# One stage of two: messages of a graph network, their sums, and the stage behind them

**Profiler page.** How to read it: one execution, slowest core, us unless ns; L and a number is a source line. 1 busy time by engine, 2 the same in 40 slices (tenths; PEclk the granted TensorE clock), 3 DMA queues, 4 the chain that set the end, 5 groups by cost and what they waited for, 6 DMA issues and landing times. The chain is left out here.

```text
span 1724.5 us, 26873 instructions
## 1 busy us (share of the span) xinstructions
PE 1368.7 (79%) x8020; PEld 1171.3 (68%) x8020; DVE 1213.7 (70%) x3500; ACT 905.4 (53%) x1796; POOL 889.3 (52%) x865
## 2 busy tenths in 40 slices
PE   4566599999988799999979999964444459999941
PEld 3455488788877688888868888853333358888831
DVE  7257566655656577777758777857877669999873
ACT  3462234433434577777566666635665644444374
POOL 5770567777774678777552343302333533433226
PEclk8799699999999899999989999975666679999955
DMA  2000697777867676777664566448998733333113
GB/s 62 2 2 2 220 315 253 256 257 253 271 226 261 209 246 246 249 258 258 222 202 158 202 206 207 151 186 290 337 343 326 302 85 91 85 93 90 55 45 142
DMA packets 129803, 330.41 MB, mean 192 GB/s; under 512 B 33772, under 2 KB 66020, under 8 KB 126870
## 3 DMA queue, kind: packets, MB, share of 16 engines
q1 hardware_dynamic: 79766, 185.96, 30.7%
q0 software_dynamic: 49920, 143.05, 25.7%
HBM read 166.44 MB, written 166.95 MB: 193 GB/s over the span
## 5 line engine op out<-in xcount | busy, mean ns | idle before, releaser
L1048 PE MATMUL ps_b<-yhi,whi 128*128 128x492 f32 (+1 forms) x960 | 398.5, 415 | 19.7 <-ACT aggT L940 15.1
L1048 PE MATMUL ps_b<-ylo,whi 128*128 128x492 f32 (+1 forms) x960 | 379.6, 395 | 0.0
L1048 PE MATMUL ps_b<-yhi,wlo 128*128 128x492 f32 (+1 forms) x960 | 379.3, 395 | 0.0
L940 ACT COPY aggT<-ps_b 128x492 f32<-128x492 f32 (+1 forms) x240 | 137.9, 575 | 313.6 <-PE ps_b L1048 313.3
L858 DVE BATCH_NORM_STATS2 stat<-aggT 128x6 f32<-128x492 f32 (+1 forms) x240 | 162.1, 678 | 147.0 <-ACT aggT L940 146.9
L700 POOL DMA_INDIRECT rows<-rows_out,node_at x160 | 187.3, 1170 | 108.9 <-ACT rows_out L946 60.9
L1048 PEld LDWEIGHTS ps_b<-yhi,whi 128*128 128x128 f32 x960 | 186.0, 194 | 51.1 <-ACT aggT L940 15.5
L1048 PEld LDWEIGHTS ps_b<-yhi,wlo 128*128 128x128 f32 x960 | 184.9, 193 | 38.6
L1048 PEld LDWEIGHTS ps_b<-ylo,whi 128*128 128x128 f32 x960 | 186.1, 194 | 30.5 <-issue 0.5
L1176 POOL DMA_INDIRECT out<-fin_out,node_at x80 | 79.2, 991 | 185.1 <-DVE fin_out L1245 94.9
L707 POOL TENSOR_TENSOR X<-X,own_row 128x1016 f32<-128x1016 f32 x40 | 96.4, 2411 | 131.6 <-ACT X L924 131.3
(11 more groups left out here) (366 smaller groups left out, 3069.7 us busy)
## 6 DMA issues: line engine op xcount, KB each, us to landing
z<-aggT SPq DMA_DIRECT2D x30, 1016.0 KB, 5.5
z<-aggT SPq DMA_DIRECT2D x30, 984.0 KB, 8.4
x_rows<-R SPq DMA_DIRECT2D x80, 256.0 KB, 4.3
fin_xr<-x_rows SPq DMA_DIRECT2D x20, 1024.0 KB, 9.0
X<-z SPq DMA_DIRECT2D x20, 1016.0 KB, 8.2
X<-z SPq DMA_DIRECT2D x20, 984.0 KB, 7.7
x<-fin_x SPq DMA_DIRECT2D x10, 1024.0 KB, 10.7
fin_X<-z SPq DMA_DIRECT2D x10, 1016.0 KB, 14.1
```

What stands on the lines that cost most here:

```text
L940: nc.scalar.copy(f.aggT[t % 2][:, j, 0:cols(t)], f.ps_b[j % 2][:, 0:cols(t)]).then_inc(x["copied"], 1)
L1048: o = nc.tensor.matmul(f.ps_b[j % 2][:, 0:n], w[:, c, j * P:(j + 1) * P], y[g % 2][:, c, 0:n], start=(c == 0 and i == 0), stop=(c == C - 1 ...
```

**Starting point.**

| | us |
|---|---|
| time, median of 3 executions (1850.93 to 1864.98) | 1859.32 |
| the profiled execution's span | 1724.5 |
| TensorE busy, share of the span | 1368.7 (79%) |
| VectorE | 1213.7 (70%) |
| ScalarE | 905.4 (53%) |
| GpSimd | 889.3 (52%) |

**Reference program.**

```python
xs = x[:, :C] @ (W_in2f_s / np.sqrt(C))
xv = jnp.einsum('nci,cf->nfi', x[:, C:].reshape(n, C, 3), W_in2f_v) / np.sqrt(C)
sj = xs[idx_j]
vj = xv[idx_j]
Yv = Y1_SCALE * u
o0a = sj * Y0
o0b = jnp.einsum('efi,ei->ef', vj, Yv) / np.sqrt(3.0)
s2 = jnp.stack([o0a, o0b], axis=-1).reshape(e, 2 * F)
ova = sj[:, :, None] * Yv[:, None, :]
ovb = vj * Y0
v2 = jnp.stack([ova, ovb], axis=2)
...
W = (h @ Wf2 + bf2) * rcut_ij[:, None]
m_s = s2 * W[:, :2 * F]
m_v = (v2.reshape(e, 2 * F, 3) * W[:, 2 * F:4 * F, None]).reshape(e, 6 * F)
...
agg = jax.ops.segment_sum(x_ij, idx_i, num_segments=n)
S = agg[:, :2 * F] @ (W1_s / np.sqrt(2 * F))
V = jnp.einsum('nmi,mc->nci', agg[:, 2 * F:8 * F].reshape(n, 2 * F, 3), W1_v) / np.sqrt(2 * F)
S = shifted_softplus(S)
S = S @ (W2_s / np.sqrt(C))
V = jnp.einsum('nci,cd->ndi', V, W2_v) / np.sqrt(C)
return jnp.concatenate([S, V.reshape(n, 3 * C)], axis=1)
...
x = _layernorm(x + _L1_gnn_ref(x, src, dst, edge_attr_20, edge_weight, edge_attr_3, ...), axis=-1)
```

**Patch.**

`messages` and `touched` become one stage whose 57 turns and three ahead are all written out. Each edge's message is multiplied by the projection weights first, and the sums by `same` (which now also carries the edge's weight) are taken of the projected messages. Nothing is carried from tile to tile: the first and last rows of each tile's sums are set aside, and the runs that cross a border are completed in one extra tile, a row for each border, behind the loop. The dot product of a row and its edge's direction is taken ahead of the first weights. Softplus, last product, statistics, layer norm and scatter of a tile follow 5 to 16 turns behind its message in the same loop; the node's own row is added into `X` by the indirect DMA itself. The root of the layer norm is taken by Ln, Exp and one Newton step. The lines removed are those of the two functions above.

```diff
...
+def messages(m, k, l, x2_dram, out_dram, by_src, ends_dram):
...
+    T, E, A, C, DD, SV, S2 = l.ps[0], l.ps[1], l.ps[2], l.ps[3], l.ps[4:6], l.ps[6], l.ps[7]
+    x0T, part = E[:, 0:P], E[:, P:3 * P]
...
+    def each_turn(body):
+        for t in range(-3, ET + 17):
+            body(t)
...
+            for b in range(ET):
+                sp.wait_ge(s["v_out"], b + 1)
+                ge(sp, raw[b % 4], 32 * (b // 4))
+                for i, lane in enumerate((0, P - 1)):
+                    sp.dma_start(ends_dram[i, b:b + 1, :], l.X[b % RX][lane:lane + 1, P:D]).then_inc(raw[b % 4], 16)
...
+            def own(b):
+                pool.wait_ge(raw[b % 4], 32 * (b // 4 + 1))
+                pool.wait_ge(s["s2"], b + 1)
+                ge(pool, own_in[b % 4], 16 * (b // 4))
+                pool.indirect_dma_start(l.X[b % RX][:], None, out_dram,
+                                        bass.IndirectOffsetOnAxis(ap=l.src[:, b:b + 1], axis=0),
+                                        compute_op=ALU.add).then_inc(own_in[b % 4], 16)
+
+            def scatter(b):
+                pool.wait_ge(s["normed"], b + 1)
+                ge(pool, put[b % 4], 16 * (b // 4))
+                pool.indirect_dma_start(out_dram, bass.IndirectOffsetOnAxis(ap=l.row[:, b:b + 1], axis=0), l.X[b % RX][:], None,
+                                        bounds_check=m.N - 1, oob_is_err=False).then_inc(put[b % 4], 16)
+
             def body(t):
+                if has(t + RG):
+                    gather(t + RG)
+                if has(t - 8):
+                    own(t - 8)
+                if has(t - 16):
+                    scatter(t - 16)
...
+            def turn(b):
+                r = b % RG
+                pe.wait_ge(got[r], 16 * (b // RG + 1))
+                pe.wait_ge(s["dot"], 3 * (b + 1))
+                ge(pe, s["xT"], 2 * b)
+                nc.tensor.transpose(T[:, 0:P], l.dot[b % 2][:], k.ident[:])
+                v = l.G[r][:, P:D].rearrange("p (c i) -> p i c", i=3)
+                for i in range(3):
+                    nc.tensor.transpose(T[:, (i + 1) * P:(i + 2) * P], v[:, i, :], k.ident[:])
+                ge(pe, s["part"], b - 2)
+                nc.tensor.transpose(x0T, l.G[r][:, 0:P], k.ident[:]).then_inc(s["turned"], 1)
+
+            def maps(b):
+                q = b % 2
+                ge(pe, s["filt_in"], b)
+                for c in range(4):
+                    o = nc.tensor.matmul(A[:, c * P:(c + 1) * P], l.Wf2c[:, c, :], l.hT[:, tile(b)], start=True, stop=True)
+                o.then_inc(s["filt"], 1)
+                pe.wait_ge(s["xT"], 2 * (b + 1))
+                ge(pe, s["wide"], 3 * (b - 1))
+                nc.tensor.matmul(DD[q][:, 3 * P:4 * P], l.Ws[:], l.xT[q][:, 0, :], start=True, stop=True)
+                ge(pe, s["msg"], 4 * b)
+                nc.tensor.matmul(C[:], l.Wv[:], l.xT[q][:, 1:5, :].rearrange("p a b -> p (a b)"),
+                                 start=True, stop=True).then_inc(s["maps"], 1)
+
+            def sums(b):
+                q = b % 2
+                pe.wait_ge(s["same"], b + 1)
+                pe.wait_ge(s["part"], b + 1)
+                ge(pe, s["v_out"], b)
+                nc.tensor.matmul(SV[:, 0:P], l.part[q][:, 0:P], l.same[q][:], start=True, stop=True)
+                pe.wait_ge(s["wide"], 3 * (b + 1))
+                nc.tensor.matmul(SV[:, P:D], l.same[q][:], l.wide[q][:].rearrange("p a b -> p (a b)"),
+                                 start=True, stop=True).then_inc(s["sums"], 1)
+
+            def project(b):
+                q = b % 2
+                pe.wait_ge(s["msg"], 4 * (b + 1))
+                ge(pe, s["part"], b)
+                pe.wait_ge(s["xT"], 2 * min(b + 2, ET - 1) + 1)
+                for c in range(2):
+                    nc.tensor.matmul(part[:, 0:P], l.msg[q][:, c, :], l.W1s[:, c, :], start=(c == 0), stop=(c == 1))
+                nc.tensor.matmul(part[:, P:2 * P], l.msg[q][:, 2, :], l.Wvv[:, 0, :], start=True, stop=True).then_inc(s["proj"], 1)
+                for c in range(3):
+                    o = nc.tensor.matmul(DD[q][:, c * P:(c + 1) * P], l.msg[q][:, 3 + c, :], l.Wvv[:, 1, :], start=True, stop=True)
+                o.then_inc(s["proj"], 1)
+
+            def product(b):
+                g = b // GS
+                pe.wait_ge(s["soft"], g + 1)
+                ge(pe, s["s2"], b)
+                nc.tensor.matmul(S2[:, 0:P], l.soft[g % 2][:, tile(b % GS)], l.W2s[:], start=True, stop=True).then_inc(s["prod"], 1)
+
             def body(t):
+                if has(t + 2):
+                    turn(t + 2)
+                if has(t + 1):
+                    maps(t + 1)
+                if has(t - 1):
+                    sums(t - 1)
+                if has(t):
+                    project(t)
+                if has(t - 6):
+                    product(t - 6)
+            each_turn(body)
...
+            nc.tensor.transpose(T[0:ET, 0:P], l.sT[:].rearrange("p (t n) -> p t n", n=P)[:, :, P - 1], k.ident[:]).then_inc(s["b_ps"], 1)
...
+            def xT(b):
+                q = b % 2
+                act.wait_ge(s["turned"], b + 1)
+                ge(act, s["maps"], b - 1)
+                nc.scalar.copy(l.xT[q][:, 0, :], x0T).then_inc(s["xT"], 1)
+                nc.scalar.copy(l.xT[q][:, 1:5, :].rearrange("p a b -> p (a b)"), T[:]).then_inc(s["xT"], 1)
+
+            def split(b):
+                act.wait_ge(s["proj"], 2 * b + 1)
+                ge(act, s["sums"], b - 1)
+                ge(act, s["wide"], 3 * (b - 1))
+                nc.scalar.copy(l.part[b % 2][:], part).then_inc(s["part"], 1)
+            def leave(b):
+                act.wait_ge(s["sums"], b + 1)
+                nc.scalar.copy(l.sT[:, tile(b)], SV[:, 0:P]).then_inc(s["s_out"], 1)
+                ge(act, put[b % 4], 16 * ((b - RX) // 4 + 1))
+                nc.scalar.copy(l.X[b % RX][:, P:D].rearrange("p (d i) -> p d i", i=3),
+                               SV[:, P:D].rearrange("p (i d) -> p d i", i=3)).then_inc(s["v_out"], 1)
+
+            def softplus(g):
+                q = g % 2
+                act.wait_ge(s["s_out"], GS * (g + 1))
+                ge(act, s["soft"], g - 1)
+                nc.scalar.activation(l.mag[q][:], l.sT[:, wide(g)], ACT.Abs).then_inc(s["mag"], 1)
+                act.wait_ge(s["mag"], g + 1)
+                nc.scalar.activation(l.mag[q][:], l.mag[q][:], ACT.Exp, scale=-1.0).then_inc(s["exp"], 1)
+                act.wait_ge(s["exp"], g + 1)
+                nc.scalar.activation(l.mag[q][:], l.mag[q][:], ACT.Ln, scale=0.5, bias=l.half[:, 0:1]).then_inc(s["log"], 1)
+            def norm(b):
+                act.wait_ge(s["scale"], b // GS + 1)
+                nc.scalar.activation(l.X[b % RX][:], l.X[b % RX][:], ACT.Identity,
+                                     scale=l.rstd[:, b:b + 1], bias=l.nmr[:, b:b + 1]).then_inc(s["normed"], 1)
+
             def body(t):
+                if has(t - 1):
+                    split(t - 1)
+                if has(t + 2):
+                    xT(t + 2)
+                if has(t + 1):
+                    filt(t + 1)
+                if has(t - 7):
+                    second(t - 7)
+                if has(t - 15):
+                    norm(t - 15)
+                if has(t - 1):
+                    leave(t - 1)
+                if has(t - 1) and t % GS == 0:
+                    softplus(t // GS - 1)
+                if has(t - 11) and (t - 10) % GS == 0:
+                    roots((t - 10) // GS - 1)
+            each_turn(body)
+            act.wait_ge(s["b_ps"], 1)
...
+            def dot(b, i):
+                r, q = b % RG, b % 2
+                x = l.G[r][:, P:D].rearrange("p (c i) -> p i c", i=3)[:, i, :]
+                if i == 0:
+                    dve.wait_ge(got[r], 16 * (b // RG + 1))
+                    ge(dve, s["turned"], b - 1)
+                    o = nc.vector.tensor_scalar(l.dot[q][:], x, l.yv[:, b, 0:1], None, ALU.mult)
+                else:
+                    dve.wait_ge(s["dot"], 3 * b + i)
+                    o = nc.vector.scalar_tensor_tensor(l.dot[q][:], x, l.yv[:, b, i:i + 1], l.dot[q][:], ALU.mult, ALU.add)
+                o.then_inc(s["dot"], 1)
+
+            def same(b):
+                ge(dve, s["sums"], b - 1)
+                nc.vector.tensor_scalar(l.same[b % 2][:], l.rows[:, P * b + 4:P * (b + 1) + 4], l.skey[:, b:b + 1],
+                                        l.pay[:, b, 2:3], ALU.is_equal, ALU.mult).then_inc(s["same"], 1)
+
+            def msg(b):
+                q = b % 2
+                dve.wait_ge(s["maps"], b + 1)
+                dve.wait_ge(s["filt_in"], b + 1)
+                ge(dve, s["proj"], 2 * (b - 1))
+                f = l.filt[q]
+                for c, x in ((0, DD[q][:, 3 * P:4 * P]), (2, DD[q][:, 3 * P:4 * P]), (1, C[:, 0:P])):
+                    nc.vector.scalar_tensor_tensor(l.msg[q][:, c, :], f[:, c, :], l.bf[:, c:c + 1], x, ALU.add, ALU.mult).then_inc(s["msg"], 1)
```

(189 more changed lines are left out.)

241 lines of the change are left out of this document (86 added, 155 removed).

**Forecast.** TensorE was taken to bound the message loop, at 5.5 us a turn. Loop -4, last stage -86, tail +31, index loads and extra tile +15 sum to -44 us: 1815 us forecast, range 1785 to 1855.

**Outcome.** The kernel now needs 2.9% less time.

| | before | after |
|---|---|---|
| time, median of 4 executions | 1861.65 us (1850.93 to 1864.98) | 1801.07 us (1789.62 to 1814.54) |
| ratio after / before | | 0.9705, 95% interval 0.9639 to 0.9771 |

A forecast was written before the change was run, and what follows sets the result against it.

The forecast's parts named there:

- The size of the turn: Message loop: TensorE still leads; 5.1 us of work a turn, taken as 5.5 us, forty-two turns making 231 us.
- 22.5 units: TensorE's work per loop turn after, in 128-column fp32 products (a transpose counts half) of 0.226 us; 26 units before.
- the gaps: Message loop: a ring of waits and ScalarE's softplus burst every fourth turn raise the turn from 5.1 to 5.5 us.
- The loop itself gives little: Message loop: forty-two turns make 231 us against 235 before, a gain of 4 us.
- The last stage, -86 us: Stage behind the loop, 1638.46 us to the end at 1724.5, goes into the loop: 86 us gained.
- What returns: Around the loop: 31 us for a 16-turn tail of own rows and scatters, about 15 for index loads and extra tile.
- The other side: Message loop: tighter waits halve TensorE's clock, turns over 7.5 us, +40 us, about 1900 us; slower overall given 0.11.

The follow-up runs named there:

- second profile of before: Kernel before, unchanged, profiled once more; 1856.08 us, ratio to before 0.9996 (0.9967 to 1.0025).

**Why the prediction came out as it did.**

**The main cause.** The last stage dissolved into the message loop brings most of it. With that stage put back behind the loop, and the messages of after left as they are, the stretch from a mark shared by all profiles (ScalarE's table load at the start of the second layer's edge preparation) to the end took 348.5 us; it took 300.9 us in after and 355.0 before. So 47.6 of the 54.1 us come from the dissolving, and 45.7 us remain of it when the extra tile is left out of both kernels. The timed runs say the same: 1847.8 us with the stage put back, 1801.07 in after. The loop pays 18.2 us for the work it takes in, and behind the loop 65.8 us go: softplus, the statistics and most scatters run on ScalarE, VectorE and GpSimd while TensorE works on messages, and the last product runs between these. That split holds for the cheaper messages: the last stage dissolved into the loop of before was not run, and there VectorE was busy 97% of a stretch, where it was busy 66% with the cheaper messages alone (32.88 of 50 us, 1580 to 1630) and 76% in after. The Trainium skill, page "Perfetto Trace Analysis", section "Optimization Strategy", says that where a kernel has regimes whose most contended engine differs, interleaving the regimes may help. The trace agrees: before, TensorE was busy all of a stretch of the loop and 2 of 20 us at the start of the last stage, where ScalarE was busy 18.5, and joining the two brought the 47.6 us.

**Why the cheaper messages gave little by themselves.** They shorten the loop by 32.3 us (241.4 to 209.2) when nothing else is put in it; the parts of the rewriting (projection per edge, nothing carried, own rows added by DMA, turns written out) were not run one by one. But the kernel with the last stage put back gained only 6.5 us from the mark, and 11 us (0.9941) as timed: the later first product cost 4.5 us, and between the last projection and the last stage there were 26.1 us instead of 1.9. Of that gap leaving out the extra tile took 9.4 us; the rest is the last own rows' DMA and the change of stage. After has no change of stage there, and its last own rows are added between scatters. It hides little of the extra tile: leaving that out saved 7.2 us in after, and 9.1 us with the last stage put back.

**The size of the turn: right.** The prediction counted 22.5 units of work on TensorE at 0.226 us, 5.1 us a turn, and took 5.5 for the gaps. Ordinary turns took 5.09 us, the mean was 5.46, and TensorE led at 92% (193.80 of 210 us, 1530 to 1740). Softplus every fourth turn does make a gap, as forecast: without its Exp and Ln (all else as in after) the loop took 215.0 us instead of 227.4. The match of 5.09 to the count is partly luck: with the last product out of the turn (the last stage put back behind the loop) it still took 5.09 us, not the 4.86 that 21.5 units give.

**"The loop itself gives little", -4 us: mis-sized.** It gave 14.1 us. The step that failed is the subtraction: 42 turns of 5.5 us after against 40 turns of 5.87 us before. The loop of before has to fill and drain as well, which the prediction counted for after alone: from its first product to its last projection it took 241.4 us, 6.6 more than 40 turns, while after took 227.4, against the 231 forecast.

**The last stage, -86 us: too small by 6.** The second profile of before has 92.4 us from the last projection to the end, the first 88.0. So 2 us are the gap between that projection and the stage's first instruction, which the prediction left out, and 4.4 us lie between two executions of the same kernel.

**What returns, +31 us for a tail of own rows and scatters and +15 for the index loads and the extra tile: too small by 6.** It was 48.0 us behind the loop and 4.4 at the start, 52.4 in place of 46. From the last projection to the end of the last tile's scatter (1745.39 to 1781.15) it took 35.8 us where 31 were forecast, and the start and the rest of the tail took 16.6 where 15 were. The term mis-sized is GpSimd's price for an own row. It was taken to be that of a scatter, 1.28 us. The DMA that adds the row takes 1.606 us on average, where the plain gather of before took 0.979, so a pair in the tail took 3.2 us instead of 2.56, which is 5 us in eight pairs. The two errors of 6 us cancel by luck, and the loop's 10 us remain: -44 forecast, -54.1 in the traces, -55 timed.

**The other side, TensorE's clock falling to half in the loop: did not happen.** The granted clock was 1.00 from 1530 to 1740 us. It was 0.50 in the tail (1750 to 1794 us), as in the last stage of before; GpSimd's issuing sets the pace for much of that tail.

**The root by Ln and Exp** was not priced in the prediction. Before, the last stage held three table loads on ScalarE of 1.283 us each (for Exp, Ln and Sqrt); after has one, at the stage's start, where the kernel asks for the set `natural_log_exp_and_others` by name (L1691), and none in the loop. The Trainium skill, page "ScalarE: Activation LUTs", section "Table sets: the hidden batching unit", says that tables are loaded as sets and that one set holds both ln and exp, so that the two need one load. The trace agrees: softplus and roots alternate in the loop of after without a load, and with the last stage put back behind the loop that stage held one load, for Sqrt. What a load at each of those changes would have cost was not run.

**What to carry to other kernels.**

Engines that stand idle while one stage's bottleneck works are room for another stage's work: here 18.2 us in the loop bought 65.8 us behind it. What is moved should be kept, where it can be, from standing ahead of the copies that the bottleneck waits for: softplus' Exp and Ln, ahead of ScalarE's copy of the projected messages (`part`), cost about 12 us. Cheaper work in a loop is not a cheaper kernel until its start and its ending are priced: 32.3 us shrank to 6.5 by a later start and by the extra tile's chain, a last DMA and a change of stage that nothing covered. And where one profile doesn't agree with the timed runs, compare stages from a mark that both kernels share, and take a second profile of the same kernel first.

**What the runs showed of the hardware that was not expected.**

An indirect DMA that adds to its target holds GpSimd longer than a plain one of the same 128 rows of 512 words. In the lines by form of after, the own rows (adding), the scatter and the edge gather (plain):

```profile
L1573 POOL DMA_INDIRECT l_X<-out,l_src x40 | 64.3, 1606 | 69.7 <-ACT l_X L1741 41.5 <-ACT l_X L1731 15.0 <-issue 13.1
...
L1580 POOL DMA_INDIRECT out<-l_X,l_row x40 | 40.9, 1021 | 13.4 <-issue 10.7 <-ACT l_X L1741 1.8 <-DMA l_X<-out,l_src 0.6
...
L1566 POOL DMA_INDIRECT l_G<-x,l_end x40 | 39.8, 994 | 46.9 <-PE l_ps L1623 24.1 <-DVE l_b_one L1896 12.8 <-issue 7.9
```

That is 1606 ns against 1021 and 994, 0.6 us for each of 40 tiles; VectorE's addition of the row is spared for it. The plain gather of the same own rows in before took 979 ns, and the adding one 1542 ns with the last stage put back behind the loop. The second surprise is the change of stage with an indirect DMA issued late, in the kernels with the last stage put back. Without the extra tile 8.8 us pass from the end of the last own rows' DMA instruction to the next stage's first instruction, and with the tile 9.1 us from the end of its scatter (1748.04 + 0.98 to 1758.09), where before the last stage began 1.9 us after the last projection. The moving of the rows is the smaller part: no DMA packet moves from 1750.5 us to the stage's start at 1756.22 in the first, and none from 1750.0 to 1758 in the second. What the rest is, the DMA's completion or the barrier, was not taken apart.
